# Attention tiles of a graph network: logits, weighted values and attention rows kept in PSUM

### What does this kernel compute?

```python
h = jnp.maximum(_layernorm(x, axis=-1), 0.0)
wh = (h @ W).reshape(n, N_HEADS, HEAD_DIM)
s_src = jnp.einsum('nhd,hd->nh', wh, a_src)
s_dst = jnp.einsum('nhd,hd->nh', wh, a_dst)
e = jax.nn.leaky_relu(s_src[src] + s_dst[dst], negative_slope=NEG_SLOPE)
m = jax.ops.segment_max(e, dst, num_segments=n)
ex = jnp.exp(e - m[dst])
denom = jax.ops.segment_sum(ex, dst, num_segments=n)
w = ex / denom[dst]
out = jax.ops.segment_sum(w[:, :, None] * wh[src], dst, num_segments=n)
x = x + out.reshape(n, OUT_DIM)
```

### Which lines change?

Three SBUF tiles go: the leaky logits (LG) overwrite their PSUM bank, the weighted values (WV) overwrite the bank of the values, and the divided attention rows (AO) overwrite the bank that they came from. Since these banks are then in use longer, three waits of TensorE name a later instruction of VectorE.

```diff
-        LG = carve(128, 2, T)
-        WV = carve(128, T)
-        AO = carve(P, J * D)
+            logit_bank = banks[2][:, 0:T]
-                v.tensor_tensor(LG[:, b, :], banks[2][:, 0:T], LS[:], ALU.max).then_inc(a_dve, 1)
+                v.tensor_tensor(logit_bank, logit_bank, LS[:], ALU.max).then_inc(a_dve, 1)
-                v.tensor_tensor_scan(MX[:, b, 1:T + 1], BK[:], LG[:, b, :], MX[:, b, 0:1], ALU.add, ALU.max).then_inc(a_dve, 1)
+                v.tensor_tensor_scan(MX[:, b, 1:T + 1], BK[:], logit_bank, MX[:, b, 0:1], ALU.add, ALU.max).then_inc(a_dve, 1)
-                v.tensor_tensor(EB[:], LG[:, b, :], MX[:, b, 1:T + 1], ALU.subtract).then_inc(a_dve, 1)
+                v.tensor_tensor(EB[:], logit_bank, MX[:, b, 1:T + 1], ALU.subtract).then_inc(a_dve, 1)
-                v.tensor_tensor(WV[:], WT[:], banks[3 + b][:, 0:T], ALU.mult).then_inc(a_dve, 1)
+                value_bank = banks[3 + b][:, 0:T]
+                v.tensor_tensor(value_bank, WT[:], value_bank, ALU.mult).then_inc(a_dve, 1)
-                v.tensor_tensor_scan(SN[:, b, :], CF[:], WV[:], 0.0 if first else SN[:, 1 - b, T - 1:T], ALU.mult,
+                v.tensor_tensor_scan(SN[:, b, :], CF[:], value_bank, 0.0 if first else SN[:, 1 - b, T - 1:T], ALU.mult,
                                      ALU.add).then_inc(a_dve, 1)
-                v.tensor_tensor(AO.rearrange("p (h f) -> p h f", h=J * HEADS),
-                                banks[5][0:P, :].rearrange("p (h f) -> p h f", h=J * HEADS),
+                heads = banks[5][0:P, :].rearrange("p (h f) -> p h f", h=J * HEADS)
+                v.tensor_tensor(heads, heads,
                                 RD.rearrange("p (h o) -> p h o", o=1).to_broadcast([P, J * HEADS, D // HEADS]),
                                 ALU.mult).then_inc(a_out, 1)
-                v.tensor_tensor(X1[:, b, :], XK[:, b, :], AO[:], ALU.add).then_inc(a_x1, 1)
+                v.tensor_tensor(X1[:, b, :], XK[:, b, :], banks[5][0:P, :], ALU.add).then_inc(a_x1, 1)
...
-                need(pe, a_dve, a_count(i - 1, "leaky"))
+                need(pe, a_dve, a_count(i - 1, "weight_arg"))
                 m.matmul(banks[2][:, 0:T], Wse[:, 0, :], ST[:], start=True, stop=False)
-                need(pe, a_dve, a_count(i - 2, "weighted"))
+                need(pe, a_dve, a_count(i - 2, "sum_v"))
                 m.matmul(banks[3 + b][:, 0:T], W0[:], ST[:], start=True, stop=True).then_inc(a_value_mm, 1)
-                need(pe, a_out, i * 2)
+                need(pe, a_x1, i)
                 turn_back(banks[5], SN[:, b, :])
```

### What does the profiler show before the change?

One profiled execution on the slowest core, in us unless ns is written; L12 is line 12 of the kernel. 1 busy time (PEld: TensorE's weight loads), 2 busy tenths in 40 slices (PEclk: granted clock), 3 DMA queues, 4 the chain that ended last, 5 costly groups with the idle time before them and its releaser, 6 DMA issues. The chain is left out here.

```text
span 2452.4 us, 37109 instructions
## 1 busy us (share of the span) xinstructions
PE 2135.8 (87%) x7934; PEld 1316.1 (54%) x7934; DVE 1835.3 (75%) x3214; ACT 1491.0 (61%) x2703; POOL 1626.7 (66%) x1478
## 2 busy tenths in 40 slices
PE   5998999999999999999666666499979997988886
PEld 3565556656656656656433343356655665555554
DVE  5776777777777777777468788689978996766664
ACT  5876787888888888888456666545543443222222
POOL 3345676676676676674488888388848773666664
PEclk9999999999999999999867766699999998999988
DMA  4446555545545545545334445222212222112221
GB/s 121 131 148 124 117 129 143 137 127 148 142 126 148 145 126 146 146 126 152 95 104 129 135 130 135 79 51 58 59 44 53 59 59 53 40 47 50 55 52 39
DMA packets 263792, 251.79 MB, mean 103 GB/s; under 512 B 67112, under 2 KB 203329, under 8 KB 263738
## 3 DMA queue, kind: packets, MB, share of 16 engines
q1 hardware_dynamic: 203490, 206.22, 29.7%
q0 software_dynamic: 59200, 44.60, 8.3%
q10 hardware_dynamic: 1048, 0.40, 0.1%
HBM read 84.79 MB, written 166.80 MB: 103 GB/s over the span
## 5 line engine op out<-in xcount | busy, mean ns | idle before, releaser
L740 POOL TENSOR_TENSOR arena<-arena 128x500 f32<-128x500 f32 x300 | 374.2, 1252 | 320.6 <-ACT arena L1245 274.3
L1460 PE MATMUL bank<-arena 128*128 128x500 f32 x1200 | 544.4, 589 | 6.5 <-DVE arena L968 6.5
L812 POOL DMA_INDIRECT work<-h_rows,h_idx x300 | 401.0, 1337 | 102.2 <-issue 86.4
L1460 PEld LDWEIGHTS bank<-arena 128*128 128x128 f32 x1200 | 213.4, 191 | 194.7 <-issue 164.8
L953 DVE SCALAR_TENSOR_TENSOR bank<-bank,bias_h,arena 128x500 f32<-128x500 f32 x300 | 222.1, 740 | 92.2 <-PE bank L1460 39.4
L1608 PE MATMUL bank<-work,Wet 128*128 128x500 f32 x600 | 268.9, 591 | 7.6 <-DVE work L1106 7.6
L968 DVE TENSOR_TENSOR arena<-arena,bank 128x500 f32<-128x500 f32 x300 | 202.4, 675 | 67.5 <-POOL arena L740 59.5
L1240 ACT ACTIVATE arena<-bank,bias_g 128x500 f32<-128x500 f32 x300 | 204.4, 681 | 76.9 <-PE bank L1466 64.4
L1455 PEld LDWEIGHTS bank<-ident,arena 128*125 128x125 f32 x1200 | 175.9, 188 | 131.0 <-issue 86.0
L1245 ACT ACTIVATE arena<-bank,bias_g 128x500 f32<-128x500 f32 x300 | 204.7, 682 | 63.1 <-DVE bank L964 31.2
L1359 ACT ACTIVATE step_parts<-arena 128x500 fp32r (+1 forms) x75 | 46.5, 620 | 301.2 <-PE bank L1645 299.0
(11 more groups left out here) (198 smaller groups left out, 4919.7 us busy)
## 6 DMA issues: line engine op xcount, KB each, us to landing
h_rows<-arena SPq DMA_DIRECT2D x100, 448.0 KB
h_rows<-arena SPq DMA_DIRECT2D x200, 224.0 KB
arena<-in_x SPq DMA_DIRECT2D x100, 224.0 KB
out<-arena SPq DMA_DIRECT2D x100, 224.0 KB
h_rows<-work SPq DMA_DIRECT2D x75, 224.0 KB
work<-slot_type SPq DMA_DIRECT2D x25, 250.0 KB, 4.2
work<-slot_dst SPq DMA_DIRECT2D x24, 250.5 KB, 3.5
h_rows<-zero_rows SPq DMA_DIRECT2D x25, 224.0 KB
```

The source lines that it names most:

```text
L740: p.tensor_tensor(Keep[:, l % 2, :], Zg[:, l % 2, :], Fd[:, par * LANES + l, :] if s == 0 else Hd[:, l, :], ALU.mult).then_inc(d_keep, 1)
L812: p.indirect_dma_start(HG[:, b, j * D:(j + 1) * D], None, h_rows[t], bass.IndirectOffsetOnAxis(ap=(h_idx if t else h0_idx)[:, k:k + 1], ax ...
L1460: return m.matmul(out_bank, Whh[:, k, :], Hd[:, l, :], start=True, stop=True)
```

### How long did it take before?

| what | value |
| --- | --- |
| time, median of 3 runs | 2444.37 us (2443.26 to 2444.52) |
| the profiled execution: its own time, its span | 2454.32 us, 2452.4 us |
| PE, DVE, ACT, POOL busy, whole span | 87%, 75%, 61%, 66% |
| stretch 1450 to 1500 us (attention): PE, DVE, ACT, POOL busy | 33.11, 40.16, 30.63, 40.86 us of 50 |
| the same stretch: granted TensorE clock, DMA share | 0.70, 0.49 |
| VectorE per tile, mean ns: max scan L1023, weight argument L1031, weighted scan L1043, residual add L1061 | 1260, 676, 1232, 692 |
| VectorE per tile, mean ns: L1027, L1029, denominator scan L1040, edge compare L1011, L1013 | 680, 680, 1254, 667, 425 |
| VectorE per tile, mean ns: leaky maximum L1008, head scaling L1053 | 652, 691 |

### What happened to the run time?

The kernel needs nearly the same time, 0.2% more.

Over 20 runs each, the changed kernel took 2448.37 us (2444.2 to 2451.24) and the kernel before 2442.32 us (2438.47 to 2451.74): ratio 1.002, with a 95% interval of 1.0014 to 1.0027. It is slower by some 3 to 7 us, where 19 us less were forecast.

The account below looks back on a forecast made before the run. The prediction took GpSimd's indirect loads, 13.7 us a tile, to bound the attention stage. About 0.8 us less a tile, 20 us over 25 tiles, against 1 us charged for the new wait, gave 2425 us, range 2412 to 2441.

Parts of the forecast that it names:

- GpSimd sets the pace before: Attention stage: GpSimd's indirect loads have no idle time but 0.30 us between two, 1.71 us a load, 13.7 us a tile.
- Loads are held while VectorE reads two SBUF streams, and four such instructions go: Attention loads: 1.6 of 13.7 us a tile are hold; PSUM operands in four VectorE instructions remove about 0.8 us.
- VectorE can follow: Attention tiles: VectorE idles 1.87 us a tile for the exponentials, of which 1.0 us can go once rows arrive earlier.
- The logits matmul starts at about the weight argument anyway: TensorE's logits matmul now waits for the previous tile's weight argument, about when it starts anyway; charged 1 us in all.
- The way to a slower end: Weight argument, low-clock matmul, scaling, leaky maximum close a loop, adding 0.5 us a tile: 2456 us; chance of slower 0.08.
- the long loads to have another cause: Part of the slower case, 2456 us: long GpSimd loads do not come from VectorE's SBUF reads; chance of slower 0.08.

### Why was the prediction wrong?

The main cause is the longer wait of TensorE that keeping the logits in their bank brings. The logits matmul of a tile now waits for the weight argument of the tile before (VectorE's last read of that bank), and this closes a loop: logits, values, turns and denominators on TensorE (7.04 us), then VectorE from the reciprocal to the next weight argument (6.68 us), 13.7 us a tile. The kernel before went at 13.6 to 13.7 us, mainly by GpSimd's loads. So the shorter loads bought nothing, and in the last two tiles, where hardly any loads run, the wait cost 1.3 to 1.9 us outright. With that one wait put into the kernel before and nothing else, the kernel took 2448.23 us, beside 2445.76 us before, at the very rhythm of the changed kernel. A second loop, over ScalarE's table loads, is as long and hid the gain as well.

Point by point:

- *GpSimd sets the pace before.* Right in the main. With ScalarE's table switches taken out of the kernel before, the stage went at the loads' pace, 13.24 us a tile, and gained only 0.4 to 0.5 us a tile. But a loop of nearly the same length stood right behind, and the prediction's sum has no term for it.
- *Loads are held while VectorE reads two SBUF streams, and four such instructions go.* Right, and the term was too small: forecast 0.8 us a tile, measured 8 x (1.404 - 1.260) = 1.15 us. VectorE's own time hardly moved, as forecast (1835.3 us busy before, 1831.6 us after). The Trainium skill, "SBUF — State Buffer", section "Who interferes with whom", says that a VectorE instruction with two SBUF inputs contends with a GpSimd instruction that reads SBUF, and that one with at most one SBUF input, outside the two-port modes, doesn't. The trace agrees: a load that began inside the scan on PSUM took 1.21 us, one inside a scan on SBUF 1.85 us.
- *VectorE can follow: of its 1.87 us of idle time a tile before the exponentials' result, 1.0 can go once rows arrive earlier.* This step failed. The idle time fell by 0.3 us. Part of it was no matter of rows: ScalarE loads a table for the square root and one for the exponentials in every tile, 1.28 us each, and in every second tile the square root's load starts only when VectorE's result for it is there, after 3.9 to 4.5 us in which ScalarE stood idle. With the new wait removed (logits in two banks, which the denominators share) and the table loads kept, the pace was 13.63 us: a second loop, as long as the first.
- *The logits matmul starts at about the weight argument anyway, so the wait costs 1 us in all.* This step failed most: once the other loop is cut, the wait costs 1.4 us a tile (13.68 us a tile with it, 12.27 us without). The logits matmul started then because rows came late (in 250 us of the stage TensorE idled 60.4 us for loaded rows); with rows early it could have started sooner (in a tile of the changed kernel its inputs lay ready 1.6 us before it began), and the wait forbids just that: the logits now stood idle 109.5 us in the same 250 us, each time until the weight argument. An order that costs nothing at today's pace can still forbid a faster one.
- *The way to a slower end: the wait closes a loop.* That came true, though it closes through the denominators and the reciprocal rather than through scaling and the leaky maximum; the low clock in it was there as named (0.50 over the logits). The time given for it, 2456 us, took the long loads to have another cause, which they had not.

That the expected gain is real, and two loops of about equal length hid it, was shown by cutting both. Cutting the table loads alone (square root replaced) left the changed kernel at 2447.97 us and 13.68 us a tile; cutting the wait alone gave 2440.11 us and 13.63 us a tile; cutting both gave 2424.05 us and 12.27 us a tile, again at the pace of GpSimd's loads. Against the kernel before with its table loads cut (2442.84 us, 13.24 us a tile), the PSUM operands without their wait are worth 1.0 us a tile. Both loops run through the logits products at the granted clock of 0.50; what a higher clock there would give was not tried.

Not settled is where all of the 6 us between the medians lie. Three profiles of before and two of after place 2.4 us in the attention stage, most of it in the last two tiles; the remainder is smaller than the 8 us by which the rest of the program varies between profiles of the same kernel.

### What carries over to other kernels?

Keeping a value in PSUM lengthens the life of a bank, and the wait that guards it is part of the price: follow it around the loop of tiles and add up the whole round, even if the wait ends late anyway in the trace of before. When an engine without idle time is relieved, compute the next round before counting the gain; here two rounds of 13.6 to 13.7 us stood under a pace of 13.6 to 13.7 us, and relief showed only when both were cut. An edit that gains nothing alone is worth trying together with the one that removes the other loop.

### What did the runs show of the hardware?

- A load issued by GpSimd took 1.21 or 1.22 us whenever it began inside a VectorE instruction on PSUM and SBUF (103 loads in the two kernels), and up to 2.15 us when it began inside one that read two SBUF tiles; half of these ended 1.08 us or more after that instruction in the kernel before. The hold also goes the other way, for one instruction: VectorE's scaling of the edge compare (a tensor_scalar, L1013 before, L1011 after) took 0.42 us, but 0.47 to 0.67 us in the seven tiles of the changed kernel where it began 0.76 to 0.95 us into a load.
- VectorE's instructions hardly became longer by reading or writing PSUM: the max scan 1260 ns before and 1256 ns after, the weight argument 676 and 672 ns, the weighting 676 and 683 ns, the leaky maximum 652 and 666 ns, the head scaling 691 and 699 ns.
- A switch of ScalarE's tables showed as 1283 ns, and the exponential began 0.01 us after the load's end (1414.32 + 1.28 = 1415.60, then 1415.61 us). The Trainium skill, "ScalarE: Activation LUTs", section "What ACT_TABLE_LOAD costs", gives the same 1283 ns and adds a drain of about 1380 ns to every switch; no such gap is in these rows (ScalarE's copy before the load ended at 1414.29 us, 0.03 us ahead of it), and the measurement decides.
- The kernel before, paced by loads and holds, stepped unevenly for most of the stage (13.3 to 14.1 us a tile); the changed one, paced by a closed loop, alternated between 13.46 and 13.85 us with hardly a change from the eighth tile on.
